# Slot tables by one-hot products on chip, earlier weights for the first expert, another opening order

**Profile.** How to read it: one execution, slowest core, us unless ns; L and a number is a source line. 1 busy time by engine, 2 the same in 40 slices (tenths; PEclk the granted TensorE clock), 3 DMA queues, 4 the chain that set the end, 5 groups by cost and what they waited for, 6 DMA issues and landing times.

```text
span 1702.5 us, 37091 instructions
## 1 busy us (share of the span) xinstructions
PE 1565.5 (92%) x12199; PEld 1268.9 (75%) x12199; DVE 1019.0 (60%) x2380; ACT 922.0 (54%) x2425; POOL 950.8 (56%) x1018
## 2 busy tenths in 40 slices
PE   5999999999999999999999999988661999999996
PEld 4777777777777777777777777755431999999996
DVE  4455667667676676767667676666434555555542
ACT  3554656556565555656556565553221666666652
POOL 3464545565556555565565556554113678777764
PEclk9999999999999999999999999997655999999998
DMA  4202212123121222212123121222204344444332
GB/s 117 72 16 91 85 42 88 47 73 104 39 83 41 87 71 72 83 41 87 49 69 108 41 73 36 82 79 54 88 26 132 88 97 97 104 99 97 49 45 26
DMA packets 131874, 122.45 MB, mean 72 GB/s; under 512 B 32833, under 2 KB 122817, under 8 KB 131777
## 3 DMA queue, kind: packets, MB, share of 16 engines
q1 hardware_dynamic: 115392, 104.33, 20.3%
q0 software_dynamic: 16384, 16.86, 6.2%
HBM read 69.89 MB, written 42.60 MB: 66 GB/s over the span
## 4 chain that ended last, share of the span: by engine, by line
PE 79%; DVE 8%; issue 4%; ACT 3%; DMA 2%; POOL 1%; SPq 1%; DVEq 0%; ACTq 0%; POOLq 0%
PE dense L357 10%; PE dense L358 8%; PE dense L359 8%; PE dense L566 7%; PE scores L441 6%; PE attn_out L522 5%; PE scoresT L485 4%; PE attn_out L540 3%; PE scoresT L502 3%; DVE self_neg_max L1231 3%; PE attn_out L358 3%; PE attn_out L357 3%; PE attn_out L359 3%; PE scores L460 2%; ACT P_rows L912 2%
## 5 line engine op out<-in xcount | busy, mean ns | idle before, releaser
L1699 POOL TENSOR_SCALAR P_rows<-P_rows,rcx 128x256 f32<-128x256 f32 x512 | 467.4, 929 | 239.9 <-DVE rcx L1239 239.3
L912 ACT ACTIVATE P_rows<-scores,neg_max 128x256 f32<-128x256 f32 x512 | 235.4, 472 | 94.2 <-DVE neg_max L1223 94.2
L1223 DVE TENSOR_REDUCE neg_max<-scores 128x2 f32<-128x512 f32 x256 | 164.8, 686 | 106.7 <-PE scores L441 106.5
L1231 DVE TENSOR_REDUCE self_neg_max<-scores 128x2 f32<-128x512 f32 x256 | 164.1, 683 | 75.6 <-PE scores L460 75.3
L936 ACT ACTIVATE PT<-scoresT 128x512 f32<-128x512 f32 x256 | 138.9, 598 | 53.7 <-PE scoresT L502 52.4
L1570 DVE TENSOR_TENSOR Hl<-hid,Hh 128x512 fp32r<-128x512 f32 x128 | 85.9, 692 | 136.7 <-ACT Hh L1099 136.7
L921 ACT ACTIVATE PT<-scoresT 128x512 f32<-128x512 f32 x128 | 76.8, 600 | 158.6 <-PE scoresT L485 158.6
L1768 POOL DMA_INDIRECT out_rows<-ys,idx x64 | 114.2, 1785 | 48.7 <-DVE ys L1586 30.5
L441 PE MATMUL scores<-KT,QT 64*128 64x256 f32 x1024 | 137.1, 385 | 3.5 <-DVE self_neg_max L1231 1.4
L522 PE MATMUL attn_out<-PT,Vx 128*64 128x256 f32 x1024 | 139.6, 394 | 0.0
L485 PE MATMUL scoresT<-ident,P_rows 128*128 128x128 f32 x1024 | 137.6, 278 | 0.2
(11 more groups left out here) (266 smaller groups left out, 4492.2 us busy)
## 6 DMA issues: line engine op xcount, KB each, us to landing
self_q<-self_q_rows SPq DMA_DIRECT2D x128, 96.0 KB, 2.6
self_k<-self_k_rows SPq DMA_DIRECT2D x128, 96.0 KB, 2.5
self_q_rows<-q_parts_hi SPq DMA_DIRECT2D x64, 128.0 KB
self_k_rows<-k_parts_hi SPq DMA_DIRECT2D x64, 128.0 KB
w1s<-in_L_ffn_w SPq DMA_DIRECT2D x8, 1024.0 KB, 5.3
w2s<-in_L_ffn_w SPq DMA_DIRECT2D x8, 1024.0 KB, 7.9
xt<-in_x SPq DMA_DIRECT2D x16, 256.0 KB, 3.7
ct<-in_ctx SPq DMA_DIRECT2D x16, 256.0 KB, 2.7
```

Of the source, the lines that this page charges most:

```text
L912: last = act.activation(PN[:, r, s, q, :], bank(Sn[s])[:, q, :], ACT.Exp, bias=nm[:, q, h:h + 1], accum_out=den[:, r, 2 * s + q:2 * s + q ...
L1223: dve.tensor_reduce(nm[:, :, 2 * t + s], bank(Sn[s]), AX_X, ALU.max, negate=True)\
L1231: dve.tensor_reduce(nmy[:, :, HT * (t // 4) + 4 * s + t % 4], bank(Sn[s]), AX_X, ALU.max, negate=True).then_inc(scores_free[s], 1)
L1699: last = pool.tensor_scalar(PN[:, t % 2, s, q, :], PN[:, t % 2, s, q, :], rcx[:, t % 2, 2 * s + q:2 * s + q + 1], None, ALU.mult)
```

**Old kernel.**

| what | before |
|---|---|
| median of 3 runs | 1703.29 us (1701.52 to 1703.66) |
| the profiled execution | 1704.28 us, span 1702.5 us |
| TensorE busy, whole span | 1565.5 us (92%) |
| TensorE busy, 85 to 1150 us | 1037.46 of 1065 us, granted clock 1.00 |
| TensorE busy, 1277 to 1320 us | 6.52 of 43 us, granted clock 0.50 |
| VectorE, ScalarE, GpSimd busy, whole span | 1019.0, 922.0, 950.8 us |
| landing of the last scatter into the slot table, on the chain | 4.36 us |
| reload of the two tables, on the chain | 3.06 us |
| indirect scatters in the slot table, 64 in all | 1012 ns each |

**Computes.**

```python
top1 = argmax(probs); m1 = one_hot(top1, 8)
top2 = argmax(where(m1 > 0, -inf, logits)); m2 = one_hot(top2, 8)
loc1 = cumsum(m1, axis=0) - 1                   # rank of the token in its first expert
loc2 = cumsum(m2, axis=0) - 1 + m1.sum(0)       # second choices come after all first ones
buf[top1, loc1] = x   (if loc1 < C)             # 8 experts, C = 1024 slots of each
buf[top2, loc2] = x   (if loc2 < C)
h = relu(buf @ w1 + b1);  y = (h @ w2 + b2) * 0.8
out = gate1 * y[top1, loc1] + gate2 * y[top2, loc2]
```

**Modification.** The two tables in HBM, the scatters and the reload are gone. A slot number is cut into two digits (slot & 127 and slot >> 7). For each token tile and choice, `hot_lo` is a 128 x 128 one-hot matrix of the low digit, and `hot_hi` one of the high digit, 128 x 64, once scaled by the token's place in its sequence (0 to 255) and once by the sequence's number plus one; both are bf16. Their product, summed over the tiles, holds each slot's token in two digits and is added to `slot_ids` in SBUF. GpSimd builds the one-hot matrices in the loop, VectorE those of the last sequence; TensorE multiplies in the next iteration's place for the ranks, and after the loop for the last sequence. An empty slot reads zero and gets a spare row. The first expert's weights are loaded in iteration 15 and split in iteration 16; the second expert's are loaded behind the store of the gates. In the opening the order of the q, k and v products is another, the second layer norm comes behind the k evictions, and the weights of the self-attention are issued ahead of the zeroing of the spare rows.

```diff
-        HEAD = ("T0", "T1", "q0", "k0", "q2", "q1", "v10", "k1", "k2", "q3", "v00", "k3")
+        HEAD = ("T0", "T1", "q0", "k0", "k1", "k2", "k3", "v10", "q1", "q2", "q3", "v00")
...
+        def slot_rows(eng, signal):
+            for t in range(TT):
+                for a in range(2):
+                    eng.tensor_scalar(hot_lo[:, t, a, :], count_up[:, :], slot_at[:, 0, t, a:a + 1], None, ALU.is_equal)
+                    for d, digit in enumerate((tok_f[:, t:t + 1], batch_f[:, 0:1])):
+                        last = eng.tensor_scalar(hot_hi[:, t, a, d, :], count_up[:, 0:NI], slot_at[:, 1, t, a:a + 1],
+                                                 digit, ALU.is_equal, ALU.mult)
+            last.then_inc(signal, 1)
...
+        def pe_slots(pe, o):
+            for a in range(2):
+                for t in range(TT):
+                    last = pe.matmul(o[:, 2 * a * NI:2 * (a + 1) * NI], hot_lo[:, t, a, :],
+                                     hot_hi[:, t, a, :, :].rearrange("p d n -> p (d n)"),
+                                     start=t == 0, stop=t == TT - 1)
+            return last
...
+            if has(b - 1):
+                pe.wait_ge(slots_ready, b)
+                pe_slots(pe, o[:, P:P + 4 * NI])
             pe.wait_ge(masks_ready, b + 1)
...
             pe_qk(pe, -1, "k", 0)
-            pe_qk(pe, -1, "q", 2)
             pe_X1(pe, -1, 0)
-            pe_qk(pe, -1, "q", 1)
-            pe_v(pe, -1, 1, 0)
-            pe_X1(pe, -1, 1)
             pe_qk(pe, -1, "k", 1)
             pe_qk(pe, -1, "k", 2)
+            pe_X1(pe, -1, 1)
+            pe_qk(pe, -1, "k", 3)
+            pe_v(pe, -1, 1, 0)
+            pe_qk(pe, -1, "q", 1)
+            pe_qk(pe, -1, "q", 2)
             pe_qk(pe, -1, "q", 3)
             pe_v(pe, -1, 0, 0)
-            pe_qk(pe, -1, "k", 3)
...
-            pe.wait_ge(ids_sel, 1)
-            pe.transpose(Dn[0][:, 0:NI], tabf[:, 0, :], ident[0:NI, 0:NI])
-            pe.transpose(Dn[0][:, NI:2 * NI], tabf[:, 1, :], ident[0:NI, 0:NI]).then_inc(idsT_full, 1)
+            pe.wait_ge(slots_ready, B)
+            pe_slots(pe, Dn[0][:, 0:4 * NI]).then_inc(slots_full, 1)
...
             def body(i):
                 xt_out(i, 0)
+                if is_late(i):
+                    weights(0, 0)
...
-            act.wait_ge(ids_ready, 1)
-            weights(0, 0)
             xtf(0, 0)
...
+                    if has(b - 1):
+                        dve.tensor_tensor(slot_ids[:, :, :, :], slot_ids[:, :, :, :],
+                                          dense("ranks")[:, P:P + 4 * NI].rearrange("p (a d n) -> p a d n", a=2, d=2),
+                                          ALU.add)
...
+                    link(dve.tensor_copy(slot_u[:, :, :], slot[:, :, :]))
+                    dve.tensor_scalar(slot_lohi[:, 0, :, :], slot_u[:, :, :], P - 1, None, ALU.bitwise_and)
+                    link(dve.tensor_scalar(slot_lohi[:, 1, :, :], slot_u[:, :, :], 7, None, ALU.logical_shift_right))
+                    dve.tensor_copy(slot_at[:, :, :, :], slot_lohi[:, :, :, :]).then_inc(slots_split, 1)
+                    if isinstance(b, int) and b == B - 1:
+                        dve.wait_ge(slots_split, B)
+                        dve.wait_ge(tok_next, B - 1)
+                        slot_rows(dve, slots_ready)
...
             x_max(-1, 0)
+            k(-1, 1)
             x_rec(-1, 0)
+            k(-1, 2)
             x_max(-1, 1)
-            k(-1, 1)
+            k(-1, 3)
+            x_rec(-1, 1)
             lnx_stats(1)
-            x_rec(-1, 1)
             lnx_apply(1)
-            k(-1, 2)
...
                 lnx_stats(i + 2)
+                if is_late(i):
+                    weights(0, 0)
...
-            def scatter(b, t):
...
-                for a in range(2):
-                    pool.indirect_dma_start(slot_d[a], bass.IndirectOffsetOnAxis(slot_u[:, t, a:a + 1], 0),
-                                            tok_i[:, t:t + 1], None, bounds_check=E * C - 1,
-                                            oob_is_err=False).then_inc(scattered, 16)
+            def slots(b):
+                if not has(b) or isinstance(b, int) and b == B - 1:
+                    return
+                hold(pool, slots_split, b + 1)
+                if not first(b):
+                    hold(pool, tok_next, b)
+                slot_rows(pool, slots_ready)
                 hold(pool, slots_ready, b + 1)
+                pool.tensor_scalar(batch_f[:, :], batch_f[:, :], 1.0, None, ALU.add).then_inc(tok_next, 1)
...
                 norm_p(i, 0)
-                scatter(i - 3, 0)
+                slots(i - 3)
                 norm_p(i, 1)
-                scatter(i - 3, 1)
...
                 place_qk(i, 1)
+                if is_late(i + 1):
+                    sp.wait_ge(*is_full("v11", B - 1))
+                    load_w(0)
...
-            for a in range(2):
-                sp.dma_start(tabs[:, a, :], slot_d[a].rearrange("(n p) a -> n (p a)", p=P))\
-                    .then_inc((ld_tab, ld_tab2)[a], 16)
...
-            load_expert(0, 0)
-            load_expert(1, 1)
+            load_b(0, 0)
+            load_b(1, 1)
             sp.wait_ge(gates_ready, 1)
             sp.dma_start(gates_d.rearrange("(p c) a -> p (c a)", p=P), gate[:, :, :].rearrange("p c j -> p (c j)"))\
                 .then_inc(gates_stored, 16)
+            load_w(1)
```

More of the change, by code:

```diff
@@ L65, in xattn_moe @@
     qk_d = [nc.dram_tensor(f"self_{n}_rows", (H, 3, SD, S), F32).ap() for n in "qk"]
-    slot_d = [nc.dram_tensor(f"slot_tokens_{j}", (E * C, 1), I32).ap() for j in range(2)]
     whole = ExitStack()
@@ L89, in xattn_moe @@
         g2c, b2c = keep("g2c", [P, KD]), keep("b2c", [P, KD])
+        NI = E * C // P
+        count_up, slot_pos, spare_id = keep("count_up", [P, P]), keep("slot_pos", [P, NI]), keep("spare_id", [P, NI])
+        slot_ids, batch_f = keep("slot_ids", [P, 2, 2, NI]), keep("batch_f", [P, 1])
         part_a = ExitStack()
@@ L133, in xattn_moe @@
         my = sa("shift_rows", [P, S])
-        spare_ids, no_ids = (OY[:, k, 0:E * C // P].bitcast(I32) for k in range(2))
         by_tile = sa("by_tile", [P, 4, TT])
@@ L146, in xattn_moe @@
         slot, oob = L2[:, :, 0:2], L2[:, :, 2:4]
-        slot_u = sa("slot_u", [P, TT, 2], U32)
-        tok_i = sa("tok_i", [P, TT], I32)
+        slot_u = sa("slot_u", [P, TT, 2], I32)
+        slot_lohi, slot_at = sa("slot_lohi", [P, 2, TT, 2], I32), sa("slot_at", [P, 2, TT, 2])
+        hot_lo, hot_hi = sa("hot_lo", [P, TT, 2, P], BF16), sa("hot_hi", [P, TT, 2, 2, NI], BF16)
         part_a.close()
@@ L157, in xattn_moe @@
         w1s, w2s = sc("w1s", [P, KD, F]), sc("w2s", [P, FT, D])
-        W1 = [(sc(f"W1h{k}", [P, KD, F], F32R), sc(f"W1l{k}", [P, KD, F], F32R)) for k in range(2)]
-        W2 = [(sc(f"W2h{k}", [P, FT, D], F32R), sc(f"W2l{k}", [P, FT, D], F32R)) for k in range(2)]
+        W1, W2 = [], []
+        for k in range(2):
+            W1.append((sc(f"W1h{k}", [P, KD, F], F32R), sc(f"W1l{k}", [P, KD, F], F32R)))
+            W2.append((sc(f"W2h{k}", [P, FT, D], F32R), sc(f"W2l{k}", [P, FT, D], F32R)))
         b1e = [sc(f"b1e{k}", [P, FT]) for k in range(2)]
@@ L171, in xattn_moe @@
         Ra = sc("route_all", [P, B, TT, 16])
[L172 to L175, removed]
+        first_own, ids_f, ids_m = (sc(n, [P, NI]) for n in ("first_own", "ids_f", "ids_m"))
         cnt = sc("cnt", [P, 2 * E])
@@ L190, in xattn_moe @@
         pool_consts, pool_rest = sem("pool_consts"), sem("pool_rest")
-        zeroed = [sem("table0_zeroed"), sem("table1_spare")]
-        spare_zeroed, spare_ready = sem("spare_zeroed"), sem("spare_ready")
+        spare_zeroed = sem("spare_zeroed")
         bias_full, bias_ready = sem("bias_full"), sem("bias_ready")
@@ L217, in xattn_moe @@
         route_link, masks_ready, macc_ready = sem("route_link"), sem("masks_ready"), sem("macc_ready")
-        slots_ready = sem("slots_ready")
-        scattered = sem("scattered")
+        slots_ready, slots_split, tok_next = sem("slots_ready"), sem("slots_split"), sem("tok_next")
         def split(src, w):
@@ L280, in iterations, with is_late @@
                 body(i)
+        def is_late(i):
+            return isinstance(i, int) and i == B
         def has(b):
@@ L627, in pe_ranks @@
             wait_dense(pe, "ranks", i)
+            o = dense("ranks")
+            if has(b - 1):
+                pe.wait_ge(slots_ready, b)
+                pe_slots(pe, o[:, P:P + 4 * NI])
             pe.wait_ge(masks_ready, b + 1)
@@ L630, in pe_ranks @@
             mm = [M[:, t, :, :].rearrange("p a e -> p (a e)") for t in range(TT)]
-            o = dense("ranks")
             pe.matmul(o[:, 0:16], upper[:, :], mm[0], start=True, stop=False)
@@ L649, in pe_biases @@
             last.then_inc(bias_full, 1)
-        cnt_full, idsT_full = sem("cnt_full"), sem("idsT_full")
-        xt_hi, pool_link, pool_b2, ld_tab2 = (sem(n) for n in (
-            "xt_hi", "pool_link", "pool_b2", "ld_tab2"))
```

(152 more changed lines are left out.)

**Effect.** The kernel needs nearly the same time, 0.31% less.

The kernel after takes 1697.73 us (median of 9 runs, 1695.09 to 1702.67), the kernel before 1703.29 us beside it. The ratio is 0.9969, with a 95% interval of 0.9956 to 0.9982: faster by 5.6 us. The forecast was 12.3 us.

What follows compares the result with a forecast made beforehand. TensorE was taken to set the pace inside the loop, and an uncovered serial chain to hold the seam before the experts. Sum: 1703.3 - 10 - 2.7 - 3 + 3.6 = 1691.2 us; predicted 1691, range 1682 to 1698.

Steps and rivals of the forecast that it cites:

- the forecast's gains: Terms taken off the time: 10 us to the ids, 2.7 us at the second gather, 3 us in the opening.
- GpSimd's one-hot rows replace scatters of similar length, off the path.: In the token loop: building one-hot rows on GpSimd takes about as long as the removed scatters; no time was charged.
- The way to a slower kernel that the forecast named: Loop: one-hot lump at twice the price stalls TensorE 1.5 us per iteration, VectorE adds as much; near 1730 us, slower 0.08.
- Products and additions in the loop: Added in 15 iterations: four TensorE products of 128 columns, 0.24 us each time, 3.6 us in all.
- The seam: Between token loop and experts: shorter serial chain brings ids 10 us earlier; split moved from beside second gather saves 2.7 us.
- The opening: Kernel's start: layer-norm statistics behind all four k evictions remove 3 of the 4 us that TensorE stood waiting.
- ScalarE's half: ScalarE's part of the first expert's weight split, moved to where ScalarE is idle for 5.2 us; nothing charged.

**Why the forecast had the direction and missed the size.**

The forecast was faster by 12.3 us, to 1691; measured was faster by 5.6 us, to 1697.7. The gains came, and larger than forecast; 14.6 us were given back in the token loop. That the direction held was in part luck: the forecast's gains came to 15.7 us, and with gains of that size the 14.6 lost in the loop and the 2.1 lost in the experts' stretch would have left the kernel about where it was.

The main cause is GpSimd. It builds the one-hot rows in one lump of 7.0 us, ahead of a softmax normalisation and of the reciprocal root of a layer norm, behind which stand VectorE's normalising operations and residual addition and then TensorE's transposes: a wait of TensorE of 1.2 us on average in 11 iterations, 13.1 us in all between 240 and 1101 us. The late root alone keeps VectorE waiting 3.9 us from 240 to 1090 us. The larger share is a collision that it brings about: VectorE's two normalising operations now run beside an addition of GpSimd and take 1.60 us instead of 0.73, 9.6 us more from 240 to 1090 us; this split is read from the timelines, not from a run that moves that addition alone. With the same rows built at another point of the iteration, where GpSimd was idle, the wait and the collision were gone, the loop's 14 middle sequences took 1004.7 us instead of 1017.1 (1002.5 before the change), and the kernel 1686.8 us instead of 1697.7.

Point by point:

- **The step that failed: "GpSimd's one-hot rows replace scatters of similar length, off the path."** The length was put down as similar and not worked out from GpSimd's rows at two sizes. The traces have 603 ns for 128x128, 579 ns for 128x64 with two arithmetic steps, and 232 ns for one column. From these and the 929 ns of 256 columns an estimate is a fixed 0.23 us, then 2.7 to 2.9 ns for each column, and, with the same fixed part, about twice that with two steps ((579 - 232) / 64 = 5.4 ns). Twelve operations take 7.0 us, where four scatters took 4.1 and stood two on each side of the normalisation. And they were on the path, through the late root and the collision behind it. GpSimd was busy for 56% of the span before; what counted was the room at this point of the iteration. The way to a slower kernel that the forecast named was this very lump, with a stall of 1.5 us in each iteration, but it stood at a chance of 8% and not in the sum.
- **The Trainium skill, "GPSIMD Engine Reference", section "4.1 Engine selection", says that elementwise work with one input runs on GpSimd at roughly line rate, and about twice as slow with two.** The trace does not agree for this form: the same one-input operations take 603 and 579 ns on GpSimd and 0.28 and 0.30 us on VectorE, which builds the last sequence's rows; a factor of 2.2 and 1.9.
- **Products and additions in the loop, 3.6 us forecast: too high.** Without them the 14 sequences took 1016.4 us instead of 1017.1, 0.7 us less, though the wait for GpSimd's work was 0.5 us longer there and may hide as much. With the rows built where GpSimd was idle, the 14 sequences, products included, took 2.2 us more than in the kernel before, which bounds the price from above.
- **The seam, 10 us to the ids and 2.7 us behind them: right in mechanism, low in size.** From the last router product's copy to the first index copy it went from 23.67 to 12.93 us, 10.7 less. From there to the first expert product it went from 15.52 to 10.44, 5.1 less. The split beside the gathers was counted; the second expert's 2 MB of weights, loaded between the gathers in the kernel before, was not. With these weights issued early again the first gathered rows came 3.1 us later and the first expert product 2.0, most of the 2.4 us that the forecast was short.
- **The opening, 3 us forecast: low.** With the old opening put back the kernel took 1704.2 us, 6.5 more than with the new one; by the traces the order is worth about 5.3 us, or 5.9 to 6.3 between executions in which TensorE's first speed-up comes at the same time. The wait for the layer norm was seen, and not that TensorE's granted clock falls to the lower of its two levels behind it: the mean from 35 to 44 us was 0.62 and 0.81 in the two executions with the old order and 1.00 in all four with the new one.
- **Loading and splitting the first expert's weights ahead of the loop's end cost nothing on the path, as the forecast had it for ScalarE's half.** From the loop's last reciprocal to the last router result, the stretch that holds the split, it took 118.75 us before and 118.46 after.
- **The experts' stretch, not in the sum, lost 2.1 us** (385.8 to 387.9 us from the first product to the end). Loading the second expert's weights earlier gave back 0.6. Most of the rest is one group in every four, one for each expert: from its transposes to the next it takes 11.74 to 11.75 us in the kernel after and in every variant of it, where the other groups, and all of the kernel before, take 11.55. Seven such groups make 1.3 us; why they are slower stays open.

The terms as measured, -5.3 for the opening, +14.6 in the loop from sequence 1 to 15, -0.9 in the rest of sequence 15 (62.75 us instead of 63.65), -0.3 from there to the router, -15.8 at the seam and +2.1 with the experts, sum to -5.6 us; the medians gave -5.6. So close a fit is partly chance, as the opening's term is a mean of two and four executions: in the two executions compared here it is -8.8, and the sum the -9.1 us by which their spans differ.

**What to carry to other kernels.**

Work moved to a lightly used engine is to be priced by that engine's own rows at two sizes, so that the fixed part and the part for each extra arithmetic step show, and it is to be placed by what stands behind it in the engine's order, not by its busy share. Before placing it, follow the next small operation behind it: here a 0.9 us reciprocal root of two columns decided when TensorE went on. Look also at which operations of other engines it then sets side by side: here that cost more than the lateness itself. A wait taken away in front of TensorE may be worth more than its length: here one of about 4 us was worth 5.3 to 6.5, as the granted clock no longer fell behind it.

**What the runs showed of the hardware.**

- On GpSimd a two-step operation of 64 columns (579 ns) costs nearly as much as a one-step operation of 128 columns (603 ns). On VectorE the two take 0.30 and 0.28 us. The kernel after's groups of GpSimd by shape, 300 to 1100 us (count, then busy us and mean ns):

```profile
L1728 POOL TENSOR_SCALAR P_rows<-P_rows,rcx 128x256 f32<-128x256 f32 x345 | 314.4, 929 | 153.2 <-DVE rcx L1262 153.2
...
L352 POOL TENSOR_SCALAR hot_lo<-count_up,slot_at 128x128 bf16<-128x128 f32 x40 | 24.1, 603 | 0.0
L354 POOL TENSOR_SCALAR hot_hi<-count_up,slot_at,by_tile 128x64 bf16<-128x64 f32 x40 | 23.2, 581 | 0.0
...
L1694 POOL TENSOR_SCALAR batch_f<-batch_f 128x1 f32<-128x1 f32 x10 | 2.3, 232 | 1.5 <-POOL hot_hi L354 1.4
```

- VectorE's two normalising operations (128x256 each) took 1.59 to 1.60 us together in each of the 12 iterations from 300 to 1120 us of the kernel after, in which they began 0.14 us behind the start of GpSimd's 1.27 us addition of 128x512. They took 0.72 to 0.73 us wherever that addition had ended, in the kernel before and with the one-hot rows built elsewhere. GpSimd's addition took 1.26 to 1.28 us either way.
- In four executions with the same opening, and the same instructions ahead, TensorE's products of 256 columns went from 0.21 to 0.12 us each at 19.3, 25.7, 26.8 and 27.0 us, behind 12 slow products in the first and 33 to 36 in the others, and head group 0 of sequence 1 followed at 83.78, 85.60, 86.30 and 86.67 us. The Trainium skill, "TensorE: Matmul & The Clock Gate", section "What's actually happening", says that the number of slow products at a kernel's start differs from run to run of one kernel; the traces agree.
